# Scatter of a chunk's rows issued in twos at the head of the next chunk instead of in one block

## The chip, the cores and the metric

The kernel runs on one core of a Trainium2 chip. The metric is the device time of one execution in microseconds (us). Three executions of the kernel before the change took 2291.9, 2292.96 and 2294.53 us; the median is 2292.96 us. The engines are TensorE (PE; its weight loads are shown as PEld), VectorE (DVE), ScalarE (ACT), GpSimd (POOL) and SyncE (SP).

## The reference, cut to what matters

The input is 2 sequences of 4096 tokens with 256 channels, in float32. A time-mixing layer with a recurrence along the tokens is followed by a layer norm, then a mixture of 32 experts with 2 experts per token, then a second layer norm:

```python
wd = exp(-exp(w))                                  # per token and channel
kv = einsum('bhi,bhj->bhij', k_t, v_t)             # the step of one token
y_t = einsum('bhi,bhij->bhj', r_t, S + u * kv)
S   = w_t[..., None] * S + kv
...
x = layernorm(x + time_mix(x))
top_w, top_i = top_k(softmax(x @ gate_w + gate_b), 2)
pos = place of the token in its expert's queue     # cumulative count over all tokens
xe  = zeros(E, C, D).at[expert, pos].add(x)        # rows past the capacity C are dropped
y   = gelu(xe @ w1 + b1) @ w2 + b2, gathered back and weighted
x = layernorm(x + y)
```

The change concerns the line `xe = ...`: each token's row is written to the slots of its two experts.

## The kernel before, in words

The program has three stages, one after the other: `time_mix`, which also chooses the experts and writes the rows to their slots in DRAM; `experts`, which runs the 32 experts in turn; and `last_norm`. Only `time_mix` is touched.

`time_mix` works through the 8192 tokens in 16 chunks of 512 tokens. One chunk has 32 lines of the recurrence (a line is one state column for 128 channels), which DVE runs as scans over the 512 tokens, L884, each after a multiply by k, L877. The lines go in 16 pairs, numbered `p` from 0 to 15. Three chunks are in work at once. While the lines of chunk `i` are scanned, stage A of chunk `i + 1` (transposes, the mixing of neighbouring tokens, the projections to w, k, v and r) and stage C of chunk `i - 1` (first norm, output projection, second norm, gate, choice of experts, slots) are cut into 32 slots, two per pair, and placed between the pairs. `AT` and `C_AT` say in which slot a step is. Every engine has its own program in this order, written out by hand, and executes it strictly in that order; semaphores tie the engines together.

POOL's program for chunk `i` is the function `body` that the change touches. For each pair it does its share of the slots of stage A and stage C, and after each odd pair the product of four scanned lines with r (`multiply`, L1277). `multiply(0)` needs the lines of pairs 0 and 1, and so on to `multiply(7)` in pair 15. Its work in stage A is the last step of the four mixes: `xm = xm + xT` (L1263) for w and k, whose product was made by DVE (L778), and a product and a sum (L1261, L1263) for v and r. The mixes of w come in pair 3 (slots 6 and 7), ahead of `multiply(1)`, and those of k in pair 4 (slots 8 and 9), behind it.

Stage C ends in slot 31, the last of pair 15. There POOL computes the slots (L1285 to L1301) and then issues eight indirect DMAs (L1310), four groups of 128 tokens by two choices of expert, each of which writes 128 rows to `xe_dram`. They read `x1_row` and the offsets `put_slot`. All of them count up the semaphore `scattered`; DVE waits for it in pair 9 of the next chunk, before it writes the next x1 into `x1_row` (L817), and POOL before it computes the next slots.

PE's program has the sums over the state (`reduce_y`, L619), which take what `multiply` wrote. `reduce_y(0)` stands in pair 4, behind the spreading of v for the lines of pair 5 (L609) and ahead of the mix of v (L515). The projection to k follows in pair 6 (`wk_sb`, L531), when POOL's mix of k is there; then those to v. ACT copies the results out (kT L1054, v L1059 and L1060), and DVE subtracts in L789.

For chunk 15 there is no next chunk to lay the last stage C under, and `last_c` does it by itself; POOL's `last_c` begins with a wait for all scatters of the chunk before.

Of the kernel before, what the change touches and what calls it, by code (L numbers as in the profile page):

```python
# [31 lines left out]
def stage_value(index, per_stage, within):  # L32

    return index * per_stage + within


def wait_from(eng, sem, value):

    if not isinstance(value, int) or value > 0:
        eng.wait_ge(sem, value)  # L40
# [53 lines left out]
def time_mix(nc, x_rows, sums, xe_dram, maa_x, maa_w, maa_k, maa_v, maa_r, maa_w1, maa_w2, decay,  # L94
# [12 lines left out]
    TPC = TC // P  # L107
# [11 lines left out]
    NSLOT = E * CAP  # L119
# [4 lines left out]
    with ExitStack() as ctx:  # L124
        def sb(name, shape, dt=F32):
            return ctx.enter_context(nc.sbuf_tensor(name, shape, dt))
# [4 lines left out]
        def sem(name):  # L131
            return ctx.enter_context(nc.semaphore(name))
# [56 lines left out]
        x1_row = sb("x1_row", [P, TPC, C + FIELDS])  # L189
# [20 lines left out]
        put_slot = sb("put_slot", [P, TPC, 2], U32)  # L210
# [84 lines left out]
        scattered = sem("scattered")  # L295
# [916 lines left out]
        def _(pool):  # L1212
# [39 lines left out]
            def stage_a(i, par, s):  # L1252
                if s == AT["x1"] + 1:
                    pool.wait_ge(xx_done, stage_value(i, 1, 1))
                for f, n in enumerate(MIXES):
                    for h in range(NH):
                        if s == AT[f"m{n}{h}"] + 1:
                            wait_drained(pool, i, f"m{n}{h}")
                            m = xm[:, XM_OF[n], h, :]
                            if n not in DVE_MIXES:  # L1260
                                pool.tensor_tensor(m, m, xx[:, h, :], ALU.mult).then_inc(weighed, 1)  # L1261
                                pool.wait_ge(weighed, stage_value(i, MIX * NH - NSHORT, f * NH + h + 1 - NSHORT))
                            pool.tensor_tensor(m, m, xT[:, h, 1:TC + 1], ALU.add).then_inc(mixed, 1)  # L1263
                for h in range(NH):
                    if s == AT[f"R{h}"] + 1:

                        wait_drained(pool, i, f"R{h}")
                        pool.tensor_tensor(xx[:, h, :], rT[:, par, h, :], kT[:, par, h, :], ALU.mult
                                           ).then_inc(rk_done, 1)

            def multiply(i, par, q):

                half = q // QH
                pool.wait_ge(scanned, stage_value(i, NU, QUAD * (q + 1)))

                wait_from(pool, reduced, stage_value(i, NQ, q - 1))
                pool.tensor_tensor(prod[:, q % 2], S[:, q % RING, :, 0:TC],  # L1277
                                   rT[:, par, half, None, :].to_broadcast([P, QUAD, TC]), ALU.mult
                                   ).then_inc(prod_done, 1)

            def stage_c(i, par, s):
                if s == C_AT["scatter"]:

                    pool.wait_ge(fresh_set, stage_value(i, 1, 1))
                    pool.tensor_tensor(seen[:], seen[:], fresh[:], ALU.add).then_inc(seen_set, 1)  # L1285
                    pool.wait_ge(c_drained, stage_value(i, NCF, 10))
                    wait_from(pool, scattered, stage_value(i, 16 * 2 * TPC, 0))
                    pool.sem_inc(wait_carrier, 1)
                    pool.tensor_scalar(past[:], pos[:], float(CAP), float(SKIP), ALU.is_ge, ALU.mult
                                       ).then_inc(placed, 1)  # L1290
                    pool.tensor_scalar(slot_f[:], row_experts, float(CAP), None, ALU.mult).then_inc(placed, 1)
                    pool.tensor_copy(x1_row[:, :, C + ROW_AT], sum_row[:]).then_inc(placed, 1)
                    pool.wait_ge(placed, stage_value(i, NPLACE, 3))
                    pool.tensor_tensor(past[:], past[:], pos[:], ALU.add).then_inc(placed, 1)
                    pool.tensor_scalar(sum_row[:], sum_row[:], float(TC), None, ALU.add).then_inc(row_moved, 1)
                    pool.wait_ge(placed, stage_value(i, NPLACE, 4))
                    pool.tensor_tensor(slot_f[:], slot_f[:], past[:].rearrange("p c t -> p t c"), ALU.add
                                       ).then_inc(placed, 1)
                    pool.wait_ge(placed, stage_value(i, NPLACE, 5))
                    pool.sem_inc(wait_carrier, 1)  # L1300
                    pool.tensor_copy(put_slot[:], slot_f[:]).then_inc(placed, 1)  # L1301
                    pool.wait_ge(weights_set, stage_value(i, 2, 2))
                    pool.wait_ge(placed, stage_value(i, NPLACE, NPLACE))
                    pool.wait_ge(row_moved, stage_value(i, 1, 1))
                    if isinstance(i, int) and i == 0:
                        pool.wait_ge(s_fill, 16 * FILLS)
                    pool.sem_inc(wait_carrier, 1)
                    for t in range(TPC):
                        for c in range(2):
                            pool.indirect_dma_start(  # L1310
                                out=xe_dram[:, :],
                                out_offset=bass.IndirectOffsetOnAxis(ap=put_slot[:, t, c:c + 1], axis=0),
                                in_=x1_row[:, t, :], in_offset=None, bounds_check=NSLOT - 1, oob_is_err=False
                            ).then_inc(scattered, 16)

            def body(i, par, do_a, do_c):
                for p in range(NPAIR):
                    if do_a:
                        stage_a(i + 1, 1 - par, 2 * p)
                    if do_c:  # L1320
                        stage_c(i - 1, 1 - par, 2 * p)
                    if do_a:
                        stage_a(i + 1, 1 - par, 2 * p + 1)
                    if p % 2 == 1:
                        multiply(i, par, p // 2)
                    if do_c:
                        stage_c(i - 1, 1 - par, 2 * p + 1)

            def last_c(i, par):
                wait_from(pool, scattered, stage_value(i, 16 * 2 * TPC, 0))  # L1330
                pool.wait_ge(row_moved, i)
                pool.sem_inc(wait_carrier, 1)
                pool.tensor_copy(x1_row[:, :, C + ROW_AT], sum_row[:]).then_inc(rows_set, 1)
                for k in range(2):
                    pool.wait_ge(half_weights, 2 * (k + 1))
                    pool.wait_ge(half_placed, 5 * (k + 1))
                    pool.wait_ge(rows_set, 1)
                    pool.sem_inc(wait_carrier, 1)
                    for t in range(2 * k, 2 * k + 2):
                        for c in range(2):  # L1340
                            pool.indirect_dma_start(
                                out=xe_dram[:, :],
                                out_offset=bass.IndirectOffsetOnAxis(ap=put_slot[:, t, c:c + 1], axis=0),
                                in_=x1_row[:, t, :], in_offset=None, bounds_check=NSLOT - 1, oob_is_err=False
                            ).then_inc(scattered, 16)

            chunks(pool, body, stage_a, last_c)
            pool.wait_ge(scattered, 16 * 2 * TPC * NCHUNK)

# [485 lines left out]
```

## Time and profile before

| | us |
|---|---|
| median of three executions | 2292.96 (2291.9 to 2294.53) |
| span of the profiled execution, first to last instruction | 2290.2 |
| `time_mix` (about) | 0 to 1285 |
| `experts` and `last_norm` (about) | 1285 to 2290 |

| engine | busy us | share of the span |
|---|---|---|
| PE | 1911.8 | 83% |
| DVE | 1816.3 | 79% |
| POOL | 1377.6 | 60% |
| ACT | 1089.8 | 48% |

The shares are means over stages with different limits. The profile lists for the profiled execution only its span; the three timed executions lie 1.7 to 4.3 us above it, which is the part that lies around the first and the last instruction. In a row of a timeline the first number is the start in us from the span's start, the second the duration of the merged instructions, and the bracket at the end tells how long the engine had been idle and what ended that.

### The profile page before, as it was taken

What the parts mean: (1) busy time and instruction counts of PE and PEld (TensorE: products, weight loads), DVE (VectorE), ACT (ScalarE), POOL (GpSimd) and SP (SyncE); (2) the same over time, 40 slices, a digit from 0 to 9 for tenths busy, and PEclk for the clock granted to TensorE, in tenths of its full rate; (3) what the DMA queues carried; (4) which work ended last, traced back from release to release, by engine and by line L of the source; (5) the groups of instructions that cost most, each with busy time, mean ns of one, the idle gap of its engine ahead of it and who ended that gap; (6) DMA issues with size and microseconds to landing.
All of it is one profiled execution on the core that took longest, in us unless ns stands there. A gap on an engine that the chain in (4) does not pass through costs nothing. (4 is left out here: it accounts for less than half of the span.)

```text
span 2290.2 us, 30789 instructions
## 1 busy us (share of the span) xinstructions
PE 1911.8 (83%) x9894; PEld 1324.9 (58%) x9894; DVE 1816.3 (79%) x3065; ACT 1089.8 (48%) x2114; POOL 1377.6 (60%) x947
## 2 busy tenths in 40 slices
PE   6887778778877887788866499999999999999980
PEld 2333433333333433334323399999999999999970
DVE  3999999999999999999996466666666666666645
ACT  2244454445543554445432355555555555555536
POOL 4767778778877787778774144444444444444440
PEclk9999999999999899999976699999999999999995
DMA  8831211121112111211110355454544554555427
GB/s 213 215 72 47 65 29 56 47 65 37 47 46 62 42 48 35 62 51 36 40 53 30 102 124 123 122 122 120 122 122 116 121 121 120 119 123 120 119 51 294
DMA packets 160587, 209.28 MB, mean 91 GB/s; under 512 B 12813, under 2 KB 136113, under 8 KB 160497
## 3 DMA queue, kind: packets, MB, share of 16 engines
q1 hardware_dynamic: 106160, 143.07, 21.3%
q0 software_dynamic: 28672, 34.78, 8.9%
q10 hardware_dynamic: 25664, 30.35, 4.9%
q8 instruction: 41, 0.67, 0.1%
q14 instruction: 50, 0.40, 0.1%
HBM read 118.65 MB, written 75.53 MB: 85 GB/s over the span
## 5 line engine op out<-in xcount | busy, mean ns | idle before, releaser
L884 DVE TENSOR_TENSOR_SCAN S<-wT,S,vb 128x512 f32<-128x512 f32 x512 | 624.6, 1261 | 0.0
L1277 POOL TENSOR_TENSOR prod<-S,rT 128x2048 f32<-128x2048 f32 x128 | 536.5, 4198 | 137.2 <-DVE S L884 136.6
L1517 PE MATMUL up<-x_parts,w_parts 128*128 128x308 f32 x3072 | 464.0, 307 | 1.5 <-DVE x_parts L1630 1.5
L1532 PE MATMUL down<-w_parts,h_parts 128*128 128x512 f32 (+1 forms) x1280 | 452.6, 396 | 0.0
L1517 PEld LDWEIGHTS up<-x_parts,w_parts 128*128 128x128 f32 x3072 | 439.1, 189 | 4.2 <-issue 1.8
L1592 POOL TENSOR_TENSOR ye<-ye,weight 128x256 f32<-128x256 f32 (+1 forms) x160 | 197.9, 1237 | 383.7 <-DVE ye L1686 383.7
L1570 ACT ACTIVATE h_full<-up,b_now 128x616 f32<-128x616 f32 x256 | 198.8, 777 | 420.8 <-PE up L1517 409.3
L1600 POOL DMA_INDIRECT sums<-ye,sum_at x160 | 283.5, 1772 | 147.3 <-POOL ye L1592 136.0
L1673 DVE TENSOR_TENSOR h_parts<-h_full,h_parts 128x616 fp32r<-128x616 f32 x256 | 206.7, 808 | 192.6 <-ACT h_parts L1570 192.3
L1535 PE MATMUL down<-w_parts,h_parts 128*128 128x256 f32 (+1 forms) x1280 | 357.4, 279 | 0.0
L877 DVE TENSOR_TENSOR vb<-vb,kT 128x512 f32<-128x512 f32 x512 | 327.5, 685 | 22.9 <-PE vb L609 22.8
L609 PE MATMUL vb<-v_stack,pick_v 128*128 128x512 f32 x512 | 211.0, 496 | 117.0 <-DVE S L884 117.0
L1532 PEld LDWEIGHTS down<-w_parts,h_parts 128*128 128x128 f32 (+1 forms) x1280 | 235.2, 184 | 65.4 <-DVE h_parts L1673 7.9
L1535 PEld LDWEIGHTS down<-w_parts,h_parts 128*128 128x128 f32 (+1 forms) x1280 | 235.5, 184 | 0.0
L609 PEld LDWEIGHTS vb<-v_stack,pick_v 128*128 128x128 f32 x512 | 90.5, 204 | 209.6 <-DVE S L884 163.3
L619 PE MATMUL ypsum<-prod,sum_y 128*32 128x512 f32 x1024 | 158.5, 695 | 57.0 <-POOL prod L1277 28.9
L1570 ACT ACTIVATE h_parts<-up,b_now 128x616 fp32r<-128x616 f32 x256 | 196.6, 768 | 0.0
L1263 POOL TENSOR_TENSOR xm<-xm,xT 128x512 f32<-128x512 f32 x128 | 138.2, 1089 | 27.1 <-DVE xm L778 22.1
L515 PE MATMUL pa<-hid_parts,maa_w_sb 128*128 128x512 f32 x384 | 132.6, 450 | 24.3 <-DVE hid_parts L783 14.7
L1310 POOL DMA_INDIRECT expert_in_rows<-x_row,put_slot x120 | 118.6, 989 | 48.4 <-issue 34.5
L1683 DVE TENSOR_TENSOR ye<-down,b_sb 128x256 f32<-128x256 f32 (+1 forms) x160 | 68.0, 425 | 92.4 <-PE down L1535 91.0
L515 PEld LDWEIGHTS pa<-hid_parts,maa_w_sb 128*128 128x128 f32 x384 | 69.7, 198 | 80.5 <-issue 23.2
(229 smaller groups left out, 2671.4 us busy)
## 6 DMA issues: line engine op xcount, KB each, us to landing
w_raw<-in_L_ffn_w_dram SPq DMA_DIRECT2D x64, 1024.0 KB, 8.1
expert_in_rows<-y_tok ACTq DMA_DIRECT2D x30, 652.5 KB, 9.3
xe<-expert_in_rows SPq DMA_DIRECT2D x32, 522.0 KB
v_stack<-v_parts SPq DMA_DIRECT2D x64, 256.0 KB, 4.5
x_tok<-in_L_attn_x_dram SPq DMA_DIRECT2D x16, 512.0 KB, 3.8
x_res<-in_L_attn_x_dram SPq DMA_DIRECT2D x16, 512.0 KB, 3.8
rows<-sums SPq DMA_DIRECT2D x16, 512.0 KB, 6.5
out_dram<-rows ACTq DMA_DIRECT2D x16, 512.0 KB, 4.7
```

What stands on the lines that cost most here:

```text
L515: last = pe.matmul(pa_of(f"m{n}{h}"), w2_sb[:, wp, f, h * P:(h + 1) * P], hid_parts[:, hp, :], start=k == 0, stop=k == 2)
L609: pe.matmul(vb[:, p % 2, g, :], pick_v[:, j % JG, :], v_stack[:, par, half, j // JG, :], start=True, stop=True).then_inc(vb_full, 1)
L877: dve.tensor_tensor(vb[:, p % 2, g, :], vb[:, p % 2, g, :], kT[:, par, half, :], ALU.mult).then_inc(kv_done, 1)
L884: dve.tensor_tensor_scan(line[:, 1:TC + 1], wT[:, par, half, :], vb[:, p % 2, g, :], line[:, 0:1], ALU.mult, ALU.add).then_inc(scanned, 1)
L1277: pool.tensor_tensor(prod[:, q % 2], S[:, q % RING, :, 0:TC], rT[:, par, half, None, :].to_broadcast([P, QUAD, TC]), ALU.mult).then_inc(pr ...
L1517: last = pe.matmul(up[:, f % 2, half, 0:HC], w1_parts[:, par, wp, k, f * P:(f + 1) * P], x_parts[:, par, xp, k, half * HC:(half + 1) * HC] ...
L1532: pe.matmul(down[0:m, (par * TILES + t) % 2, :, :], h_parts[:, 0, f, t * P:t * P + m], w2_parts[:, par, :, f, :], start=f == 0, stop=False)
L1535: last = pe.matmul(down[0:m, (par * TILES + t) % 2, 0, :], h_parts[:, 1, f, t * P:t * P + m], w2_parts[:, par, 0, f, :], start=False, stop ...
L1570: act.activation(out.rearrange("p (a b) -> p a b", a=2), up[:, f % 2, :, 0:HC], ACT.Gelu, bias=b1_now[:, par, f:f + 1]).then_inc(gelu_done, 1)
L1592: pool.tensor_tensor(ye[0:m, par, t, :], ye[0:m, par, t, :], weight[0:m, par, t:t + 1].to_broadcast([m, C]), ALU.mult).then_inc(y_weighed, 1)
L1600: pool.indirect_dma_start(out=sums[:, :], out_offset=bass.IndirectOffsetOnAxis(ap=sum_at[0:m, par, t:t + 1], axis=0), in_=ye[0:m, par, t, ...
L1673: dve.tensor_tensor(h_parts[:, 1, f, :], h_full[:, f % 2, :], h_parts[:, 0, f, :].bitcast(F32), ALU.subtract).then_inc(h_low, 1)
```

## The change

The block of eight indirect DMAs is taken out of slot 31 of stage C. A function `scatter(t)` issues two of them. In `body`, `scatter(p)` is called at the head of each of the first four pairs, from the third chunk on (the first two have nothing to scatter yet). For the last chunk but one, whose scatter would fall into a chunk that does not exist, the four calls stand at the head of `last_c`.

```diff
                     pool.sem_inc(wait_carrier, 1)
-                    for t in range(TPC):
-                        for c in range(2):
-                            pool.indirect_dma_start(
-                                out=xe_dram[:, :],
-                                out_offset=bass.IndirectOffsetOnAxis(ap=put_slot[:, t, c:c + 1], axis=0),
-                                in_=x1_row[:, t, :], in_offset=None, bounds_check=NSLOT - 1, oob_is_err=False
-                            ).then_inc(scattered, 16)
+
+            def scatter(t):
+
+                for c in range(2):
+                    pool.indirect_dma_start(
+                        out=xe_dram[:, :],
+                        out_offset=bass.IndirectOffsetOnAxis(ap=put_slot[:, t, c:c + 1], axis=0),
+                        in_=x1_row[:, t, :], in_offset=None, bounds_check=NSLOT - 1, oob_is_err=False
+                    ).then_inc(scattered, 16)
 
             def body(i, par, do_a, do_c):
                 for p in range(NPAIR):
+                    if p < TPC and not (isinstance(i, int) and i < 2):
+                        scatter(p)
                     if do_a:
                         stage_a(i + 1, 1 - par, 2 * p)
...
             def last_c(i, par):
+                for t in range(TPC):
+                    scatter(t)
                 wait_from(pool, scattered, stage_value(i, 16 * 2 * TPC, 0))
```

## Rows read from the trace of the kernel before

**Rows 1.** The page, the span in 40 slices, busy tenths of DVE.
```profile
DVE  3999999999999999999996466666666666666645
```

**Rows 2.** Windows of one chunk each: length, busy us (x instructions) per engine, PEclk, DMA.
```profile
645.10:719.20 74.10, 59.54 (x249) 28.41 (x247) 70.80 (x111) 35.68 (x89) 59.63 (x39) 0.96 0.17 49
719.20:795.50 76.30, 63.32 (x247) 30.25 (x246) 70.78 (x111) 35.70 (x89) 60.09 (x39) 0.88 0.16 46
...
869.60:945.40 75.80, 59.70 (x248) 28.06 (x247) 70.74 (x111) 35.68 (x89) 59.69 (x39) 0.95 0.16 47
```

**Rows 3.** DVE's waits, 200 to 1242 us: total us, times, longest us.
```profile
DVE vb L877 <- PE vb L609: 20.4, 22, 2.4
DVE rstd L804 <- ACT rstd L1109: 9.8, 13, 0.8
...
DVE v_parts L789 <- ACT v_full L1060: 4.8, 13, 0.4
```

**Rows 4.** Timeline of POOL, head of the chunk at 645 us.
```profile
643.65 4.19 POOL L1277 TENSOR_TENSOR prod<-S,rT 128x2048 f32<-128x2048 f32 x1 [6.72 <-DVE S L884]
...
651.51 1.07 POOL L1310 DMA_INDIRECT expert_in_rows<-x_row,put_slot  x1 [0.89 <-POOL put_slot L1301]
...
660.57 0.98 POOL L1310 DMA_INDIRECT expert_in_rows<-x_row,put_slot  x1 [0.30 <-issue]
661.55 4.22 POOL L1277 TENSOR_TENSOR prod<-S,rT 128x2048 f32<-128x2048 f32 x1
665.69 2.16 POOL L1263 TENSOR_TENSOR xm<-xm,xT 128x512 f32<-128x512 f32 x2
...
671.95 2.13 POOL L1263 TENSOR_TENSOR xm<-xm,xT 128x512 f32<-128x512 f32 x2
```

**Rows 5.** Timeline of PE, the same chunk.
```profile
665.82 1.07 PE L619 MATMUL ypsum<-prod,sum_y 128*32 128x512 f32 x8 [0.96 <-POOL prod L1277]
...
668.11 0.72 PE L609 MATMUL vb<-v_stack,pick_v 128*128 128x512 f32 x2 [0.33 <-DVE S L884]
...
674.23 1.95 PE L531 MATMUL pa<-xm,wk_sb 128*128 128x512 f32 x4 [1.19 <-POOL xm L1263]
```

**Rows 6.** Timeline of PE, the chunks at 719 and 870 us.
```profile
740.27 1.93 PE L619 MATMUL ypsum<-prod,sum_y 128*32 128x512 f32 x8 [1.97 <-POOL prod L1277]
...
748.73 1.95 PE L531 MATMUL pa<-xm,wk_sb 128*128 128x512 f32 x4 [0.47 <-POOL xm L1263]
...
898.80 3.57 PE L531 MATMUL pa<-xm,wk_sb 128*128 128x512 f32 x4 [1.93 <-POOL xm L1263]
```

**Rows 7.** Windows around three stretches of PE; columns as in rows 2.
```profile
674.20:676.20 2.00, 1.97 (x8) 0.76 (x12) 2.00 (x4) 0.04 (x1) 1.92 (x2) 1.00 0.00 0
738.60:745.40 6.80, 5.13 (x16) 2.69 (x16) 6.80 (x8) 1.17 (x3) 6.80 (x4) 0.50 0.00 0
...
898.90:902.30 3.40, 3.40 (x5) 0.86 (x6) 3.40 (x6) 0.00 (x0) 3.29 (x3) 0.51 0.02 5
```

**Rows 8.** Timeline of DVE, the chunks at 645, 719 and 870 us.
```profile
651.70 2.43 DVE L884 TENSOR_TENSOR_SCAN S<-wT,S,vb 128x512 f32<-128x512 f32 x2
...
683.38 0.69 DVE L789 TENSOR_TENSOR v_parts<-pa,v_parts 128x512 fp32r<-128x512 f32 x1 [0.37 <-ACT v_full L1060]
...
687.73 0.69 DVE L817 TENSOR_TENSOR x_row<-pc,x_res 128x512 f32<-128x512 f32 x1
...
753.86 1.30 DVE L877 TENSOR_TENSOR vb<-vb,kT 128x512 f32<-128x512 f32 x2 [1.04 <-PE vb L609]
...
783.11 1.30 DVE L877 TENSOR_TENSOR vb<-vb,kT 128x512 f32<-128x512 f32 x2 [1.92 <-PE vb L609]
...
905.57 1.30 DVE L877 TENSOR_TENSOR vb<-vb,kT 128x512 f32<-128x512 f32 x2 [2.35 <-PE vb L609]
```

**Rows 9.** DMA issues, 640 to 800 us: count, median us from issue to landing.
```profile
expert_in_rows<-x_row,put_slot POOLq DMA_INDIRECT x16, 2.4
```

**Rows 10.** Timeline of POOL in the experts: an indirect DMA behind a product.
```profile
1324.70 1.61 POOL L1600 DMA_INDIRECT sums<-ye,sum_at  x1 [0.89 <-POOL ye L1592]
```

## The prediction

> **What bounds the kernel now.** I read the page first: DVE is at nine tenths in the slices of `time_mix` and falls to six in the experts [rows 1], so inside `time_mix` time is won only where DVE stands still. Then one window per chunk: DVE works 70.7 to 70.8 us in each of them, while the chunks take 74.1, 76.3 and 75.8 us [rows 2]. Whatever the change does must show in the 3.3 to 5.5 us per chunk in which DVE is idle. The list of DVE's waits says for whom: 20.4 us for the spread v of PE, 9.8 us for the root of the second norm on ACT, 4.8 us for v's copy on ACT (13 chunks with the full pattern) [rows 3]. No wait of DVE is for a scatter or for POOL directly.
>
> POOL is behind some of these waits all the same. Its timeline at the head of a chunk is one unbroken row: the product of the old chunk's last lines starts at 643.65, the slots follow, the first indirect DMA starts at 651.51, the last ends at 661.55, then come `multiply(0)` (4.22 us), the two mixes of w at 665.69, `multiply(1)`, and the two mixes of k at 671.95, which end at 674.08 [rows 4]. PE begins the projection to k at 674.23, having waited 1.19 us for POOL [rows 5]; in the other two chunks it waits 0.47 and 1.93 us for the same thing [rows 6]. What follows (k, the first norm's rows, v) ends in DVE's wait of 0.37 us for v's copy in this chunk, and in waits for the spread v of 1.04 and 2.35 us in the other two [rows 8]. So the path that sets the end of a chunk's first half is: last scan, POOL's row up to the mix of k, projection to k, DVE. A us that POOL's row gets longer before the mix of k is a us of DVE; a us that it gets shorter gives at most the waits behind it.
>
> **The change, part by part.** *What moves.* The scatters of 14 chunks, 112 DMAs; those of the last but one stay where they are in effect, since `last_c` follows the place of the old block at once. "In twos" is what the code says, not what POOL will do: POOL reaches slot 31 when DVE has gone on to the next chunk, so pairs 0 to 3 of POOL's program run back to back. Between `scatter(0)` and `scatter(1)` POOL has no instruction, between `scatter(2)` and `scatter(3)` neither. The only instruction that changes places is `multiply(0)`, which goes ahead of the last four DMAs. All eight still stand ahead of the mixes of w and k.
>
> *The new row.* Eight DMAs take 651.51 to 661.55, 10.04 us: the first 1.07, each further one 0.30 of gap and 0.97 to 0.98 [rows 4]. Four therefore end at 651.51 + 1.07 + 3 x 1.28 = 656.42. `multiply(0)` needs the scans of pair 1, which end at 651.70 + 2.43 = 654.13 [rows 8], so it starts at once and ends at 656.42 + 4.22 = 660.64, 5.1 us earlier than the 665.77 of before. Then the other four: a gap, 0.97 or 1.07, and 3 x 1.28. With a gap of 0.30 they end at 665.75 to 665.85, against 665.77 for the same work before. The mix of k is moved by -0.02 to +0.08 us per chunk. Thirteen of the 14 chunks have a projection to k behind it: -0.3 to +1.0 us in all.
>
> *The gap after a product* does not occur before the change. The nearest rows are 0.30, DMA behind DMA [rows 4], and 0.89, DMA behind a product [rows 10] or behind the cast of the slots [rows 4]; but in both places of 0.89 the DMA waits for the result of the instruction ahead of it, and `scatter(2)` waits for nothing. I take 0.30. Upper end: 0.89 and a first DMA of 1.07, (0.59 + 0.10) x 13 = +9.0 us. Lower end: the issue is prepared under the product and the gap is nought, -0.30 x 13 = -3.9 us.
>
> *What `multiply(0)` gives.* PE waits for it in `reduce_y(0)`, 0.96 us in one chunk and 1.97 in the other [rows 5, 6]; that goes. But PE's next stop comes right behind: the spreading of v for the following lines needs a scan of DVE and starts at 668.11 after a wait of 0.33 for it [rows 5]. That wait becomes 1.3, and the projection to k starts when POOL has the mix, as before. The stall is not on the path; it is replaced by a longer one for DVE and POOL. Gain for DVE: nothing.
>
> *What the later DMAs cost.* The last four are issued 4.2 us later and the last ends at about 665.8 instead of 661.55. With 2.4 us to landing [rows 9] the rows are out at 668.2; the first to wait is DVE's L817, at 687.73 [rows 8], 19 us later. If that cover went, DVE would wait directly. SP issues nothing that waits for the scatter, and ACT neither. On POOL's queue they go past `multiply(0)` alone.
>
> The sum is 0.4 us (the middle of -0.3 and +1.0) on the profiled 2290.2 us. The median run is 2.8 us above that span, so I forecast 2292.96 + 0.4 = 2293.4 us.
>
> **The rivals.** *A, slower: TensorE's clock falls at the projection to k.* In the chunk at 870 us the four matmuls took 3.57 us at a granted clock of 0.51, after PE had waited 1.93 us for POOL; in the chunk at 645 they took 1.95 us at 1.00 [rows 5 to 7]. 0.5 is the 1.2 GHz level, 1.00 that of 2.4 GHz. Behind the slow ones stands DVE's wait of 2.35 us; in the chunk at 719, where they ran fast, it is 1.04 [rows 8]. The change moves 1 to 2 us of PE's idle time from ahead of `reduce_y(0)` to just ahead of this projection, so in more chunks the clock may be down there. The price is 1.3 us in a chunk like that at 719 and 2.35 in one like that at 645. It decides from two more chunks at the higher price or four at the lower (4.7 and 5.2 us). In half of the 13 chunks at the higher price it is 6.5 x 2.35 = 15 us: 2308 us; between the two lies 2303, which I take for it. Against it: in the chunk at 645 PE is tied to DVE's scan at 668.11 either way, so the stretch ahead of the projection is unchanged there.
>
> The Trainium skill, "TensorE: Matmul & The Clock Gate", section "Why this matters for your kernels", advises against idle gaps of PE between bursts of matmuls, because the clock then goes back to half. The slow rows agree with it. By that rule alone the time would be that of rival A.
>
> *B, slower: the gap after the product is 0.89,* as behind the experts' products [rows 10]: 2302 us. Against it: nothing to wait for.
>
> *C, faster: the clock recovers.* In the chunk at 719 PE ran at 0.50 from 738.6 to 745.4, just behind its wait for `multiply(0)` [rows 6, 7]; without that wait it may stay up, and the waits for the spread v in the second half (1.92 us at 783.11, rows 8) may fall with it. All such waits together are 20.4 us [rows 3]; about half of them hang on PE's clock: 2283 us. Against it: in this chunk the projection to k ran at full speed and began straight out of its wait for POOL's mix [rows 6], whatever the clock had been before it.
>
> *D, a little faster: the gap is nought:* 2289 us.
>
> **How the numbers follow.** Forecast 0.60, A 0.13, B 0.10, C 0.11, D 0.06. 0.2%, 4.6 us, is about what a measurement of this kernel tells from no change: 2288.4 to 2297.5. C and half of D lie below: 0.14, with a little of the forecast's tail 0.15. A and B lie above: 0.23. The rest is 0.62. The range reaches to C and to A and B: 2284 to 2303.
>
> **What would show it.** In the new profile POOL's row should be four DMAs, `multiply(0)`, four DMAs, mixes; the gap ahead of the fifth DMA reads 0.3 (0.9 is B, none is D). PE's waits for `prod` at `reduce_y(0)` should be gone, and its waits for the scans and for `xm` longer. The mix of k should end as far behind the chunk's last scan as now, 674.08 - 643.65 = 30.4 us. DVE should work 70.8 us in chunks of 74 to 76 us. The matmuls of the projection to k at 3.6 us in more chunks than now are A; waits for the spread v well under 20 us are C. The prediction is wrong if the mix of k moves by over 0.4 us per chunk or if DVE's idle time per chunk moves by as much.

## The result and the profile after the change

Six executions of the changed kernel have a median of 2297.93 us (2294.99 to 2301.91), six of the kernel before on the same chip 2291.86 us (2291.43 to 2294.53). The ratio is 1.0024 with a 95% interval of 1.0013 to 1.0036: slower, by about the 0.2% that can be told from no change. A second set (the run e5 below) gave 1.0022 [1.0013, 1.0032]. The profiled execution took 2297.59 us, its span is 2295.9 us against 2290.2 before. Forecast were 2293.4 us and no change.

POOL's row, in the timeline of POOL at the head of the chunk at 649 us, which answers to [rows 4] (start, us, engine, line, operation; in brackets the idle time before it and its end):

```profile
647.71 4.20 POOL L1277 TENSOR_TENSOR prod<-S,rT 128x2048 f32<-128x2048 f32 x1 [6.74 <-DVE S L884]
...
655.65 1.07 POOL L1312 DMA_INDIRECT expert_in_rows<-x_row,put_slot  x1 [0.89 <-POOL put_slot L1301]
...
660.56 4.23 POOL L1277 TENSOR_TENSOR prod<-S,rT 128x2048 f32<-128x2048 f32 x1
664.95 1.01 POOL L1312 DMA_INDIRECT expert_in_rows<-x_row,put_slot  x1 [0.16 <-issue]
...
668.83 0.97 POOL L1312 DMA_INDIRECT expert_in_rows<-x_row,put_slot  x1 [0.30 <-issue]
669.82 2.16 POOL L1263 TENSOR_TENSOR xm<-xm,xT 128x512 f32<-128x512 f32 x2
...
676.06 2.15 POOL L1263 TENSOR_TENSOR xm<-xm,xT 128x512 f32<-128x512 f32 x2
```

Four DMAs, `multiply(0)`, four DMAs, mixes. The gap ahead of the fifth DMA is 0.16 us. The mix of k ends at 678.21, 30.50 us behind the start of the row; before it was 30.43 [rows 4].

DVE's waits, 200 to 1248 us (total us, times, longest), which answer to [rows 3]:

```profile
DVE vb L877 <- PE vb L609: 28.8, 23, 2.6
DVE rstd L804 <- ACT rstd L1109: 9.8, 13, 0.8
DVE v_parts L789 <- ACT v_full L1060: 3.4, 10, 0.4
```

DVE waits 8.4 us longer for PE's spread v and 1.4 less for v's copy; its wait for `rstd` stays. Windows of one chunk each, and one around a projection to k (columns as in [rows 2]):

```profile
649.10:724.50 75.40, 59.85 (x247) 28.12 (x246) 70.70 (x110) 35.77 (x89) 59.86 (x39) 0.95 0.17 48
724.50:800.10 75.60, 60.05 (x247) 28.02 (x246) 70.79 (x111) 35.66 (x89) 59.84 (x39) 0.95 0.16 47
...
876.80:951.00 74.20, 59.17 (x249) 28.10 (x248) 70.91 (x111) 35.67 (x89) 59.89 (x39) 0.96 0.16 48
678.40:681.40 3.00, 3.00 (x8) 0.80 (x12) 3.00 (x5) 0.00 (x0) 2.92 (x3) 0.61 0.02 5
```

DVE works 70.7 to 70.9 us in a chunk, as before. The twelve chunks that lie between 194 and 1101 us take 900.8 us before and 906.45 after: 5.65 of the 5.7 us of the span. And PE in the chunk at 649, then at the projections of the three chunks behind it (timeline of PE, to be read beside [rows 5, 6]):

```profile
668.21 1.07 PE L619 MATMUL ypsum<-prod,sum_y 128*32 128x512 f32 x8
...
671.52 0.74 PE L609 MATMUL vb<-v_stack,pick_v 128*128 128x512 f32 x2 [1.35 <-DVE S L884]
...
675.72 0.73 PE L609 MATMUL vb<-v_stack,pick_v 128*128 128x512 f32 x2 [0.74 <-DVE S L884]
...
678.35 3.06 PE L531 MATMUL pa<-xm,wk_sb 128*128 128x512 f32 x4 [1.90 <-POOL xm L1263]
...
753.72 3.33 PE L531 MATMUL pa<-xm,wk_sb 128*128 128x512 f32 x4 [1.89 <-POOL xm L1263]
...
829.44 3.55 PE L531 MATMUL pa<-xm,wk_sb 128*128 128x512 f32 x4 [2.08 <-POOL xm L1263]
...
906.02 1.95 PE L531 MATMUL pa<-xm,wk_sb 128*128 128x512 f32 x4 [1.20 <-POOL xm L1263]
```

`reduce_y(0)` no longer waits for `prod`; the waits have gathered ahead of the projection to k (1.35, 0.74 and 1.90 us); and its first four matmuls, 1.95 us at a granted clock of 1.00 [rows 5, 7], take 3.06 to 3.55 us, at 0.61 here. In the chunk at 877 the last wait is 1.20 us, and the projection runs at full speed. Behind the first of these projections stands DVE's wait (timeline of DVE):

```profile
685.12 1.30 DVE L877 TENSOR_TENSOR vb<-vb,kT 128x512 f32<-128x512 f32 x2 [2.32 <-PE vb L609]
```

I counted this in the trace of every kernel, over the same twelve chunks: a projection is slow where its first four matmuls take 2.7 us or more in place of 1.95. Before, the one to k is slow in 4 chunks and the one to r in 2; after, in 7 and 5. DVE's waits for the spread v behind the projection to k go from 12.6 to 17.4 us, those behind the projection to r from 5.4 to 7.7, and those for v's copy from 4.4 to 3.1. The three together are +5.8 us, the whole loss in these traces.

The chunks before sort in a way that the prediction doesn't have. In three of the twelve, that at 719 us among them, the clock falls at `reduce_y(0)` ([rows 7], 738.6 to 745.4) and the projection to k runs at full speed straight behind it. In four it is the projection to k itself that is slow. In five neither is. After, no chunk loses its clock at `reduce_y(0)`, seven at the projection to k, and five at neither. That reading is a count; the experiments test it.

### The profile page after: what moved, and what is told of

It reads as the page before. It is cut to its first block and busy times, and to the rows that moved or that the text cites. A ratio compares the mean times of both kernels' runs of the same rounds, so it can differ in the third digit from the quotient of the medians.

```text
span 2295.9 us, 30789 instructions
## 1 busy us (share of the span) xinstructions
PE 1916.6 (83%) x9894; PEld 1321.8 (58%) x9894; DVE 1816.2 (79%) x3065; ACT 1089.2 (47%) x2114; POOL 1378.5 (60%) x947
## 5 line engine op out<-in xcount | busy, mean ns | idle before, releaser
L1261 POOL TENSOR_TENSOR xm<-xm,xx 128x512 f32<-128x512 f32 x64 | 81.4, 1272 | 54.8 <-ACT xm L1044 54.8
```

## The experiments

The theory: the change takes away PE's stall at `reduce_y(0)`, PE's idle time then stands just ahead of the projection to k, and the clock falls there in more chunks. The rivals: the four late DMAs cost something in themselves, or POOL's new order does. The results, with the ratio to the kernel before on the same chip; the last three columns are from each one's trace:

| kernel | median us (lowest to highest) | ratio [95%] | slow k of 12 | slow r of 12 | twelve chunks us |
|---|---|---|---|---|---|
| before | 2291.86 (2291.43 to 2294.53) | 1 | 4 | 2 | 900.8 |
| after | 2297.93 (2294.99 to 2301.91) | 1.0024 [1.0013, 1.0036] | 7 | 5 | 906.5 |
| e1 after, the stall put back | 2293.23 (2290.01 to 2295.83) | 1.0002 [0.9993, 1.0011] | 0 | 6 | 900.8 |
| e2 after, PE busy ahead of k | 2293.28 (2290.84 to 2296.47) | 1.0002 [0.9993, 1.0011] | 0 | 5 | 899.9 |
| e3 before, PE busy ahead of k | 2292.94 (2291.57 to 2295.67) | 1.0002 [0.9993, 1.0011] | 0 | 2 | 900.1 |
| e4 later twos | 2284.84 (2281.59 to 2285.59) | 0.9964 [0.9951, 0.9978] | 0 | 10 | 893.7 |
| e5 after once more | 2299.3 (2293.67 to 2306.25) | 1.0022 [1.0013, 1.0032] | 11 | 2 | 910.3 |
| e6 after, PE busy ahead of k and r | 2280.53 (2277.4 to 2284.54) | 0.9938 [0.9925, 0.9951] | 0 | 0 | 888.9 |
| e7 before, PE busy ahead of k and r | 2293.53 (2290.59 to 2299.2) | 0.9998 [0.999, 1.0007] | 0 | 0 | 899.9 |
| e8 later twos, PE busy ahead of r | 2271.7 (2270.86 to 2272.06) | 0.99 [0.9885, 0.9914] | 0 | 0 | 879.5 |
| e9 before, PE busy ahead of r | 2288.92 (2283.48 to 2291.74) | 0.9978 [0.9969, 0.9987] | 5 | 0 | 899.5 |
| e10 after, PE busy ahead of r | 2295.64 (2290.24 to 2301.57) | 1.0007 [0.9998, 1.0017] | 8 | 0 | 904.1 |

Where an expectation gives a count, it may stand one off the table's, as it was taken over twelve chunks that begin one earlier.

**e1: a stall put back.** PE waits again at `reduce_y(0)`, now for a scan of DVE; POOL's new order stays.

```diff
                 pe.wait_ge(prod_done, stage_value(i, NQ, q + 1))
+                if q == 0 and i >= 2:
+                    pe.wait_ge(scanned, stage_value(i, NU, 2 * LAG + 1))
```

> The changed kernel, and PE's reduce_y(0) waits again for something late: the first scan of pair 4 on DVE, about 21 to 22 us after a chunk's start, where before the change it waited for multiply(0) until 20.7 to 21.1 us. POOL's program stays the changed one. Clock theory (the change gathers PE's idle time just ahead of the projection to k, and the clock falls there in more chunks): PE's idle time in the 7 us ahead of the projection falls from 2.8 us to 2.3 us or less, the projection takes 3 us or more in at most 5 of the 13 chunks with a full pattern (7 in the changed kernel, 4 before), and the time goes back to 2290 to 2294 us. Theory that the split block itself costs (DMAs beside other work of DVE and POOL): nothing comes back, 2296 to 2300 us. Phase theory (any shift disturbs a lucky pattern of before): no direction, 2292 to 2302 us.

A wait was added, and the loss was gone: 1.0002, an interval that doesn't touch that of the change. Timeline of PE in e1, and windows at the two places (the profile names no releaser for the new wait):

```profile
739.61 1.93 PE L621 MATMUL ypsum<-prod,sum_y 128*32 128x512 f32 x8 [2.12 <-issue]
...
747.59 1.95 PE L531 MATMUL pa<-xm,wk_sb 128*128 128x512 f32 x4
```

```profile
739.60:743.60 4.00, 3.99 (x13) 1.95 (x14) 4.00 (x5) 0.44 (x1) 4.00 (x3) 0.50 0.08 28
747.60:749.60 2.00, 2.00 (x8) 0.76 (x12) 2.00 (x5) 1.96 (x5) 1.92 (x2) 1.00 0.03 8
```

PE stalls 2.12 us, the clock is at 0.50 behind that, the work up to the projection takes longer, so PE doesn't wait there, and the projection runs at 1.00. In all twelve chunks of e1 the clock falls at `reduce_y(0)` (from 2.6 us ahead of its start to 1.5 behind it) and the projection to k is fast. POOL's order and the late DMAs are the same as in the change, so they cost nothing by themselves. PE's wait ahead of the projection to k is 1.22 us at most. The projection to r was slow in 6 chunks in place of 5.

**e2 and e3: PE kept busy ahead of k.** Extra matmuls whose result nobody reads (the bank is written over by the projection) fill PE's waits, two behind the decay's projection and four ahead of the wait for the mix of k. The same edit on both kernels:

```diff
+            def keep_busy(i, name, count):
+                if i >= 1:
+                    a_fill(i, name)
+                    for _ in range(count):
+                        pe.matmul(pa_of(name), pick_v[:, 0, :],
+                                  pick_v[:, 0:4, :].rearrange("p j m -> p (j m)"), start=True, stop=True)
...
                     last.then_inc(a_full, 1)
+                    keep_busy(i, "K0", 2)
...
                             a_fill(i, f"{n}{h}")
+                            if f"{n}{h}" == "K0":
+                                keep_busy(i, "K0", 4)
```

> The changed kernel, and PE fills its idle time ahead of the projection to k with matmuls nobody reads: two behind the decay projection and four ahead of the wait for POOL's mix, each 128x512, into the bank that the projection overwrites. Clock theory: the clock does not fall there any more, the projection takes 1.95 us in all 13 chunks, DVE's waits for the spread v at about 36 us into a chunk fall from 2.3 to 1.0 us or less, and the time falls by 7 times 1.3 to 2.3 us, to 2282 to 2289 us. Theory that the split block itself costs: the extra matmuls give nothing or cost a little, 2297 to 2301 us.

> The kernel before, with the same extra matmuls of PE. Clock theory: four chunks have a slow projection to k, so it gains about 4 times 1.3 to 2.3 us, to 2282 to 2288 us, and against the changed kernel with the same matmuls the difference is under 2 us, since POOL's mix of k ends at the same place in both. Theory that the split block itself costs: it stays 5 to 6 us under the changed kernel with the matmuls.

The difference between the two vanished as expected (2293.28 and 2292.94). The size did not come: both were to gain against the kernel before, and neither did. In e2 no projection to k is slow, but 5 to r are. In e3 the clock falls at `reduce_y(0)` in 9 of the 12 chunks, and the projection to k starts up to 30.4 us into the chunk in place of 29.1 to 29.5. DVE's waits for the spread v behind k and behind r are 9.3 and 10.3 us in e2, 14.9 and 4.9 in e3: the two times are equal, but not by the same waits. To take the clock's loss away at one place isn't to be rid of it.

**e4: later twos.** The calls of `scatter` stand at the heads of pairs 0, 2, 3 and 5, so that the last two DMAs come behind the mix of k.

```diff
-                    if p < TPC and not (isinstance(i, int) and i < 2):
-                        scatter(p)
+                    if p in SCATTER_AT and i >= 2:          # SCATTER_AT = (0, 2, 3, 5)
+                        scatter(SCATTER_AT.index(p))
```

> The changed kernel with the four twos at the heads of pairs 0, 2, 3 and 5 in place of 0, 1, 2 and 3: the first in the time in which POOL would wait for the scans of pair 1, the next two behind multiply(0), the last behind the mixes of k. My path theory (POOL's row up to the mix of k sets the end of a chunk's first half): the mix of k ends about 2 us earlier (27 in place of 29 us after the chunk's start), DVE's waits for the spread v at 36 us fall by 1 to 2 us in most chunks, and the time falls to 2275 to 2288 us, below both kernels. Rival (the last two lie ahead of the mix of v, which comes 0.4 us later, and that decides): no gain, 2294 to 2300 us.

Timeline of POOL in e4, in the chunk at 716 us, then PE's projections to k and to r there, and the window of the latter:

```profile
733.08 0.97 POOL L1312 DMA_INDIRECT expert_in_rows<-x_row,put_slot  x1 [0.30 <-issue]
734.06 2.16 POOL L1263 TENSOR_TENSOR xm<-xm,xT 128x512 f32<-128x512 f32 x2
...
740.31 2.13 POOL L1263 TENSOR_TENSOR xm<-xm,xT 128x512 f32<-128x512 f32 x2
742.60 1.01 POOL L1312 DMA_INDIRECT expert_in_rows<-x_row,put_slot  x1 [0.16 <-issue]
```

```profile
742.83 1.88 PE L531 MATMUL pa<-xm,wk_sb 128*128 128x512 f32 x4
...
768.56 3.52 PE L531 MATMUL pa<-xm,wr_sb 128*128 128x512 f32 x4 [1.80 <-POOL xm L1263]
```

```profile
768.60:772.00 3.40, 3.40 (x5) 1.36 (x6) 2.87 (x5) 0.58 (x3) 3.40 (x1) 0.53 0.00 0
```

The mix of k ends 26.5 to 27.1 us into the chunk, the projection starts at 27.1 to 27.8 and is never slow, and DVE's wait behind it is nought in all twelve chunks. What is left is the projection to r, slow in ten: DVE waits 17.1 us behind it, against 5.4 before. The kernel is faster all the same, 0.9964.

**e5: the change once more,** so that e6 and e7 have it beside them.

> The changed kernel as it is, beside the others on the same chip, to see whether its 0.24% repeats. If it does: 2296 to 2299 us, 4 to 6 us above the kernel before. If the first measurement was a matter of the chip or of chance: within 2 us of the kernel before.

2299.3 us, ratio 1.0022. The projection to k was slow in 11 chunks here and the one to r in 2 (7 and 5 in the first profile), in an execution of 2304.18 us: the places move from one execution to the next. In three of the eleven the clock had fallen around `reduce_y(0)` too, though PE did not wait there; it was back at 1.00 before the projection, PE waited 2.18 to 2.55 us ahead of that, and it was slow all the same. So the fall at `reduce_y(0)` by itself does not spare the projection.

**e6 and e7: PE kept busy ahead of k and r.** As e2 and e3, with five more matmuls ahead of the wait for the mix of r:

```diff
+                            if f"{n}{h}" == "R0":
+                                keep_busy(i, "R0", 5)
```

> The changed kernel with extra matmuls of PE ahead of the projection to k (two and four) and now also five ahead of the projection to r, where the clock fell in 5 of 12 chunks once it no longer fell at k. Clock theory: both projections take 1.95 us in all chunks, DVE's waits for the spread v of 1.6 to 1.9 us at 60 to 64 us into a chunk fall to 0.2, and against the run with the matmuls at k alone 9 us go: 2282 to 2286 us. Rival (the matmuls cost PE as much as the clock gives back): 2291 to 2296 us.

> The kernel before with the same extra matmuls at both places. Clock theory: 2283 to 2290 us; it still stalls PE at reduce_y(0) and has slow stretches there, which the extra matmuls prolong, so it comes out 0 to 4 us above the changed kernel with the same matmuls. So with the clock held up the order of the two kernels turns round, or they are equal. Theory that the split block itself costs: the changed kernel stays 4 to 6 us slower.

With the clock held up at both projections the change is worth 13.0 us, 2280.53 against 2293.53. DVE's waits of e6, then waits of DVE and PE in e7, 200 to 1242 us:

```profile
DVE vb L889 <- PE vb L621: 5.4, 8, 0.9
```

```profile
DVE vb L889 <- PE vb L621: 20.9, 14, 2.0
...
PE ypsum L631 <- POOL prod L1289: 32.8, 16, 6.2
```

No projection is slow in either. What e7 still has is the wait for `multiply(0)`. Timeline of PE and a window in its chunk at 717 us:

```profile
737.93 1.94 PE L631 MATMUL ypsum<-prod,sum_y 128*32 128x512 f32 x8 [1.66 <-POOL prod L1289]
...
743.51 1.99 PE L529 MATMUL pa<-xm,dw_sb 128*64 128x512 f32 x4
...
747.38 1.88 PE L543 MATMUL pa<-xm,wk_sb 128*128 128x512 f32 x4
```

```profile
738.00:744.60 6.60, 6.60 (x19) 3.13 (x20) 6.60 (x9) 1.65 (x3) 6.60 (x4) 0.57 0.00 0
```

PE stalls 1.66 us, runs at 0.57 over the next 6.6 us, and comes to the projection to k at 30.25 us into the chunk; the mix of k was there at 29.1. So here the stall at `reduce_y(0)` is on the path, in ten of the twelve chunks. The extra matmuls are part of that delay: without them, in the chunk at 719 of the kernel before, PE still waited 0.47 us for POOL there [rows 6]. So 13 us is what the change is worth in their company.

**e8: later twos, PE kept busy ahead of r.** The edits of e4 and the five matmuls.

> The twos at the heads of pairs 0, 2, 3 and 5, with five extra matmuls of PE ahead of the projection to r. In the run without them the projection to r was slow in 9 of 12 chunks and DVE's waits behind it came to 15.4 us. Clock theory: those fall to about 2 us, the projection takes 1.95 us, and the time falls from 2284.8 to 2269 to 2274 us. Rival (these waits have another cause, as the last product of r and k): no change, 2283 to 2287 us.

2271.7 us, ratio 0.99: 22 us faster than the kernel before on the same chip (2294.02) and 28 faster than the change there (e5). No projection is slow, and in the twelve chunks one wait of DVE for the spread v is left, of 0.48 us. One chunk's window:

```profile
562.60:635.89 73.29, 60.05 (x252) 29.10 (x252) 70.51 (x110) 35.79 (x89) 59.99 (x39) 0.97 0.18 51
```

73.3 us for 70.5 us of DVE's work, against 74.1 to 76.3 for 70.8 before [rows 2].

**e9 and e10: PE kept busy ahead of r alone,** on the kernel before and on the change.

> The kernel before, with five extra matmuls of PE ahead of the projection to r alone. Its projection to r was slow in 2 of 12 chunks, its projection to k in 4. Clock theory: the two slow ones at r go (3.4 us), the pattern at k stays about as it is: 2287 to 2292 us.

> The changed kernel with the same five. Its projection to k was slow in 7 and in 10 of 12 chunks in two profiles, that to r in 5 and 2. Clock theory: r recovers (3 to 8 us), k stays slow in 6 or more chunks: 2290 to 2296 us, still 2 to 6 us above the kernel before with the same matmuls. If the slow projection to k were not what makes the change cost, the two kernels would come out equal, or the changed one faster as in the run with matmuls at both places.

The two differ by 6.7 us, as the bare kernels did (6.1). So the projection to r is not what makes the change slower. Held up there, each of the two gains about 0.2%. Waits of DVE in e9 and in e10:

```profile
DVE vb L886 <- PE vb L618: 19.6, 13, 2.4
```

```profile
DVE vb L886 <- PE vb L618: 25.6, 10, 3.9
```

Taken together: a stall put back at `reduce_y(0)` mends k and takes the loss away with POOL's order as it is (e1); with the clock held up at k alone the two kernels are equal (e2, e3); at r alone, the loss stays (e9, e10); at both, the change wins (e6, e7). That the loss comes by TensorE's clock, and not by the DMAs or POOL's order, is shown by e1 and e6. That the projection to k is enough for it, without the one to r, is shown by e9 and e10; e2 and e3 by themselves would not show it, as each pays in another place.

**What stays open.** In which chunk, and at which of the three places, the clock falls is not settled. In the change the five chunks with a fast projection to k have the same idle time ahead of it as the seven in which it is slow (2.8 to 2.9 us in the 7 us before it). In those five DVE stood idle 1.1 to 1.2 us in all over the first 16 us of the chunk, in the seven 0.65. PE's last wait, for POOL's mix, goes with it: 1.16 to 1.53 us in the five, 1.89 to 2.21 in the seven. Over the 60 chunks of before, after, e5, e9 and e10 it is 0.28 to 1.57 us ahead of a fast projection to k and 1.88 to 2.55 ahead of a slow one, but for one chunk of e5 (1.10, and slow). Yet the projection to r, where it is not held up, has a wait of 1.78 to 1.83 us in every chunk of before, after and e5, fast or slow, so the wait alone doesn't decide. These things go together; no run tells what makes which. Nor is it settled how the loss divides between the two projections. In the first profile the seven take 1.8 us more than the seven chunks with 0.65 us before, and the five 3.9 more than the five others before, as the projection to r is slow in three of them; in e5 it is slow in two chunks alone, both of them slow at k too.

## Why the prediction was right or wrong

*What bounds it.* Right. POOL's row sets the mix of k and DVE's idle time is what counts; e4, where the mix comes 2 to 3 us earlier, takes all of DVE's waits behind the projection to k away.

*What moves, and the new row.* Right. Between the DMAs POOL runs as forecast, and the mix of k, forecast to move by -0.02 to +0.08 us, ends 28.97 to 29.37 us into the chunk where it ended 29.00 to 29.40 before.

*The gap after a product.* 0.16 us, between the 0.30 taken and the nought of rival D; far from rival B's 0.89. The first DMA takes 1.01. By the prediction's sum that would save 0.1 us a chunk, but nothing came of it: the mix of w begins 14.17 us behind the first DMA, and began 14.18 behind it before [rows 4]. The sum had taken the end of `multiply(0)`, 665.77, for the start of the mix, which begins 0.08 us ahead of it.

*What the later DMAs cost.* Nothing, as forecast: e1 has them and its time is that of before, and the one wait of DVE for a scatter, in `last_c`, is 7.8 us before and after.

*What `multiply(0)` gives.* This is the step that failed. The sum took a stall of PE that isn't on the path as one that can be moved freely, "replaced by a longer one for DVE and POOL". It moved to a place where it cost: in seven chunks of twelve, four before, the projection to k ran at the low clock, and DVE waited 4.8 us more behind it and 2.3 more behind the projection to r. The term was put at 0 and is about 6 us. One of the prediction's own signs of being wrong came with it: DVE's idle time per chunk was not to move by over 0.4 us, and 5.65 us over twelve chunks are 0.47.

*Rival A* named this mechanism, with 0.13 and 2303 us. Its price behind the projection to k holds: DVE waits 2.3 to 2.6 us in the slow chunks (2.35 forecast), against 0.74 to 1.04 in the chunks where the clock fell at `reduce_y(0)`, and before the change a chunk of the former kind takes 75.8 to 75.9 us, one of the latter with a fast projection to r 74.5: the lower price, 1.3 us. The number of chunks was three more of the twelve, not half. Its "against" holds for the chunk at 645. Before, DVE stood idle 1.21 us over the first 16 us of that chunk and of the four others in which the clock fell at neither place; in the seven others (0.65 us) it fell at `reduce_y(0)` in three and at k in four. After, there are again five and seven of each sort. The five keep a wait of 1.16 to 1.53 us ahead of a projection that stays fast (1.16 to 1.55 before), and all seven fall at k. What the "against" left out is the three chunks like that at 719: the wait in them was 0.28 to 0.83 us, and after the change none of the seven has less than 1.89. PE comes to the projection earlier, POOL does not.

The advice of the Trainium skill that the prediction weighed ("TensorE: Matmul & The Clock Gate", section "Why this matters for your kernels") points the right way here: matmuls put into the idle gaps of both projections took 19 us off the change (e6 against e5), though nothing off the kernel before (e7, 0.9998). But what the gap costs depends on what comes behind it: e1 adds an idle gap of 2 us, and is faster than the change.

*Rival C* read the low clock at [rows 7] as a loss that the change would give back. It was the other way round: in the three chunks where the clock fell at `reduce_y(0)`, PE was slowed until POOL's mix was ready and then ran the projection at full speed, with DVE waiting 0.74 to 1.04 us behind it in place of 2.35. Taking the stall away took that cover away. The gain that C described exists, but only where the projections are held up as well: e6.

The forecast of no change was therefore wrong, by a small measure: 2297.93 us is 0.4 us beyond what it called no change. It is inside the range because that reached to the rivals, not because the step held.

## What to carry to other kernels

A stall that is off the path isn't free to be moved when the engine's clock hangs on how it idles: look where the idle time goes, and what runs right behind it. Count every occurrence of a stretch (here twelve chunks, sorted by where the clock fell) before one chunk is taken for all; the three rows read closely were one of each kind, and the sum went by one. And where an engine waits just ahead of work that others wait for, a few matmuls into a bank that is written over anyway are a cheap trial, at every such place at once: measured against the kernel they were put into, they gained nothing or 0.2% at one place alone, nothing at both in the kernel before, 0.8% at both in the change, and 0.6% with the later twos, where only one place was left.

## What the runs showed of the hardware

An indirect DMA issued behind an operation of POOL for which it doesn't wait follows it after 0.16 us (behind the product in the change, behind the mix of k in e4), against 0.30 behind another DMA.

One small operation of POOL at the head of a chunk takes 0.95 to 1.30 us in place of 0.2, not the same one in every chunk. Timelines of POOL and of DVE after the change:

```profile
652.72 0.18 POOL L1292 COPY x_row<-sum_row 128x4 f32<-128x4 f32 x1
652.99 1.05 POOL L1294 TENSOR_TENSOR past<-past,pos 128x8 f32<-128x8 f32 x1
654.01 0.22 POOL L1295 TENSOR_SCALAR sum_row<-sum_row 128x4 f32<-128x4 f32 x1
```

```profile
652.75 1.22 DVE L770 TENSOR_TENSOR xx<-xT 128x1024 f32<-128x1024 f32 x1
```

It is the one that meets DVE's subtraction of 128x1024. The Trainium skill, "GPSIMD Engine Reference", section "8. Key points", says that GpSimd shares its SBUF interfaces with VectorE and contends with its instructions that have two inputs in SBUF; these rows agree with it. It is 0.8 to 1.1 us of POOL's row in each chunk, ahead of the mix of k; nothing was tried on it.
